# Zero products ahead of the first wait: the order of TensorE's first instructions in a pre-norm attention and ternary feed-forward block

## The chip, the cores and the metric

The kernel runs on one core of a Trainium2 chip. The time is that of the device in microseconds (us), the median of several executions; the profile is of one execution more, whose own time stands beside its span. The engines are TensorE (PE in the profile, its weight loads PEld), VectorE (DVE), ScalarE (ACT), GpSimd (POOL) and SyncE (SP), which here only issues DMAs.

## The reference

One layer on x of 4 batches by 512 tokens by 256 features: linear attention with 16 heads, and a feed-forward part with ternary weights, each behind a layer norm and added to its input.

```
Q, K = relu(proj(Wq, bq)) * decay, relu(proj(Wk, bk)) * decay      # decay = exp(-pos / n)
V = proj(Wv, bv)
KV = einsum('bhnd,bhne->bhde', K, V);  Ksum = K.sum(axis=2)
Z = 1.0 / (einsum('bhnd,bhd->bhn', Q, Ksum)[..., None] + 1e-6)
attn(x) = merge_heads(einsum('bhnd,bhde->bhne', Q, KV) * Z) @ Wo.T + bo

tq(w): s = mean(|w|) + 1e-8;  clip(round(w / s), -1, 1) * s
ffn(x) = (silu(x @ tq(W_up).T) * (x @ tq(W_gate).T)) @ tq(W_down).T

x = x + attn(layernorm(x))
x = x + ffn(layernorm(x))
```

## The kernel before, in words

The order of every engine's instructions is written out by hand, and semaphores between the engines carry the dependencies; nothing is reordered by a planner. A batch is one unit of work: four tiles of 128 tokens. Accuracy is kept by splitting float32 operands in a high and a low part (`x_hi`, `x_lo`, names end in `_hi` and `_lo`): ScalarE makes the high part, GpSimd or VectorE the low one, and TensorE multiplies high by high, high by low and low by high in float32r.

The change touches the first microseconds. SyncE loads, in this order, Wk, a first part of the constants (identity, mask, decay, bk), the first batch of x in two halves, Wq, the other biases and then the large weights and later batches. Before anything can be projected, two things have to be prepared:

- *The weights are centred*, which takes the mean of the layer norm out of the product. `mean_of_weight(n)` (line 1204) multiplies a tile of 1/256 by Wk (n = 0) or Wq (n = 1), VectorE subtracts the result (`centre_weight`, 850), ScalarE makes the high part (`high_of_weight`, 569) and GpSimd the low part (`low_of_weight`, 422).
- *x is turned* so that its features lie on the partitions. `turn_x0(j)` (line 1211) transposes one half of the first batch on TensorE by the identity in the constants; ScalarE makes the high part (`high_of_xT0`, 574) and VectorE the low part (`low_of_xT0`, 856).

`project_k` and `project_q` (`project`, line 1219) then run three passes, x_hi by w_hi (L1229), x_hi by w_lo (L1234), x_lo by w_hi (L1238). VectorE applies rstd, decay and the bias (`bias_k` L868, `bias_q` L877), and between them it normalises x itself (L842). VectorE's own order at the start is: centre Wk, statistics and variance of x, low part of x (first half), centre Wq, low part of x (second half), bias of K, normalising, bias of K, normalising, biases of Q. GpSimd's is: fill the constants in SBUF, decayed bias of K, low part of Wk, rstd, decayed bias of Q (both L391), low part of Wq, low parts of k and y.

*Zero products*: `keep_warm(n)` (line 1442) issues n matmuls of 128 rows by 512 columns over a float16 tile of zeros (`warm`) into a bank of PSUM that nobody reads until it is overwritten. They stand in several places of TensorE's order, all at line 1444. The tile is zeroed by GpSimd (line 383), its fourth instruction; `warm_zeroed` tells it. In the profile's names these products are `down<-warm`.

Of the kernel before, what the change touches and what calls it, by code (L numbers as in the profile page):

```python
# [35 lines left out]
TERNARY_EPS = 1e-8  # L36
ACT_SCALE = 1024.0
HID_SCALE = 0.5
WARM_PRODUCTS = (8, 6)
HID_BUFS = 3  # L40

ALU = mybir.AluOpType
# [59 lines left out]
def preln_block(nc, x, xT, wk, wq, wvo, w_up, w_gate, w_down, const, out):  # L102
    with ExitStack() as ctx:
# [6 lines left out]
        def sem(name):  # L110
            return ctx.enter_context(nc.semaphore(name))
# [118 lines left out]
        warm_zeroed, filled, mean_filled = sem("warm_zeroed"), sem("filled"), sem("mean_filled")  # L230
# [962 lines left out]
        def _(pe):  # L1193
# [10 lines left out]
            def mean_of_weight(n):  # L1204

                pe.wait_ge((wk_in, wq_in)[n], 16)
                for d in range(DH):
                    last = mm(mean_ps[n][:, 0:D], mean_of[:], w_raw[n][:, d], start=d == 0, stop=d == DH - 1)  # L1208
                last.then_inc(s_wmean, 1)
# [80 lines left out]
            def high_kx(i, b):  # L1290

                d = KX_ORDER[i]
                ps, f = attn_ps[d][:, 0:D], part(d, P)
                pe.wait_ge(s_y_hi, b * 2 + 2)
                pe.wait_ge(s_k_hi, b * 2 + 2)
                pe.wait_ge(s_k_lo, b * 2 + 2)
                if i:
                    pe.wait_ge(s_ksum, b + 1)
                elif b == 1:
                    pe.wait_ge(s_y2T_lo, 1)  # L1300
                elif b:
                    wait_q(pe, b, 1)
                for t in range(T):
                    mm(ps, y_hi[:, t, f], k_hi[:, t], start=t == 0, stop=False)  # L1304
                    mm(ps, y_hi[:, t, f], k_lo[:, t], start=False, stop=False)
# [127 lines left out]
            def sum_scale(n):  # L1433

                pe.wait_ge(abs_done, n + 1)
                if n < 2:
                    pe.wait_ge(s_k, 2)
                else:
                    pe.wait_ge(s_y2T_lo, DH)
                mm(scale_ps[n][:, n:n + 1], ones[:], abs_part[:, n:n + 1], start=True, stop=True).then_inc(abs_summed, 1)  # L1440

            def keep_warm(n, bank=down_ps[1], width=SEQ):
                for _ in range(n):
                    mm(bank[:, 0:width], warm[:, 0:P], warm[:, 0:width], start=True, stop=True)  # L1444

            pe.wait_ge(mean_filled, 1)
            mean_of_weight(0)
            pe.wait_ge(warm_zeroed, 1)
            keep_warm(WARM_PRODUCTS[0])
            pe.wait_ge(cst_in, 16)  # L1450
            turn_x0(0)
            turn_x0(1)
# [7 lines left out]
            sum_k(0)  # L1460
            high_kx(0, 0)
            sum_scale(0)
            keep_warm(WARM_PRODUCTS[1])
            high_kx(1, 0)
            low_kx(0, 0)
            low_kx(1, 0)
# [183 lines left out]
```

## Time and profile before

| | |
|---|---|
| time, median of 3 runs | 164.92 us (164.91 to 165.14) |
| the profiled execution's own time | 165.8 us |
| its span, first to last instruction | 164.0 us |
| TensorE (matmuls) busy | 156.1 us, 95% of the span |
| VectorE, ScalarE, GpSimd busy | 116.3 (71%), 92.0 (56%), 96.9 us (59%) |
| mean granted TensorE clock | 0.997 |
| chain that ended last, by engine | TensorE 85%, VectorE 4%, ScalarE 4%, DMA 2%, GpSimd 2% |

The span is shorter than the profiled execution's time, as it leaves out what lies ahead of the first and behind the last instruction. The busy share of TensorE counts matmuls whose ends are modelled, so a busy TensorE isn't one at its peak rate. The chain of waits is read from the last instruction back: at each step to what released it, or to the instruction ahead of it on its engine.

### The profile page before, as it was taken

The numbers are of one execution on the slowest core, as the hardware profiler recorded it, in microseconds if no ns is written. First come the engines' busy times: TensorE is split into PE (matmuls) and PEld (weight loads), VectorE is DVE, ScalarE is ACT, GpSimd is POOL, SyncE is SP. The second block draws the span as 40 slices with busy tenths as digits, with TensorE's granted clock in tenths as the row PEclk, the third lists the DMA queues.
The fourth block names the chain that finished last, engine by engine and source line by source line (L and its number), as shares of the span: only waits on it lengthen the run. The fifth ranks groups of instructions, "written<-read, shape, count | busy, mean of one in ns | idle before, by whom it ended". The sixth has DMA issues, their size and how long they took to land.

```text
span 164.0 us, 2798 instructions
## 1 busy us (share of the span) xinstructions
PE 156.1 (95%) x1014; PEld 114.8 (70%) x1014; DVE 116.3 (71%) x239; ACT 92.0 (56%) x159; POOL 96.9 (59%) x102
## 2 busy tenths in 40 slices
PE   1999999999999999999999999999999999999991
PEld 1489888988875887478876864887677657546670
DVE  0659899897998689749846796899548883355153
ACT  3147688977579935826678026370742562564630
POOL 3776969869966964794199956460252560270700
PEclk9999999999999999999999999999999999999998
DMA  4999970000000000330000030060001106003003
GB/s 158 339 414 424 412 306 2 0 4 0 2 0 2 4 0 0 64 64 4 0 2 0 4 128 0 0 126 6 0 0 79 53 0 128 2 0 132 0 0 128
DMA packets 9373, 12.24 MB, mean 75 GB/s; under 512 B 6672, under 2 KB 6672, under 8 KB 8976
## 3 DMA queue, kind: packets, MB, share of 16 engines
q1 hardware_dynamic: 9360, 12.06, 21.6%
q8 instruction: 8, 0.13, 0.3%
q14 instruction: 5, 0.04, 0.1%
HBM read 8.39 MB, written 2.10 MB: 64 GB/s over the span
## 4 chain that ended last, share of the span: by engine, by line
PE 85%; DVE 4%; ACT 4%; DMA 2%; POOL 2%; issue 1%; DVEq 1%; ACTq 0%
PE down L1418 7%; PE up L1382 7%; PE up L1386 7%; PE gate L1382 7%; PE down L1419 7%; PE gate L1386 7%; PE down L1444 4%; PE gate L1208 2%; PE bank_b L1336 2%; PE bank_a L1348 2%; DMA wk_raw<-in_wk_dram 2%; PE bank_b L1304 1%; PE bank_b L1361 1%; PE bank_b L1365 1%; PE bank_a L1304 1%; PE bank_a L1313 1%
## 5 line engine op out<-in xcount | busy, mean ns | idle before, releaser
L468 POOL TENSOR_TENSOR hid_lo<-hid,hid_hi 128x512 f16<-128x512 f32 x27 | 32.2, 1200 | 40.7 <-ACT hid_hi L655 40.7
L975 DVE SCALAR_TENSOR_TENSOR hid<-silu,hid_scale,gate 128x512 f32<-128x512 f32 x31 | 23.0, 743 | 14.3 <-PE gate L1386 8.4
L647 ACT ACTIVATE silu<-up,up_scale 128x512 f32<-128x512 f32 x32 | 22.0, 686 | 13.5 <-PE up L1386 12.7
L1418 PE MATMUL down<-qdT,hid_hi 128*128 128x256 f16 x120 | 27.7, 273 | 0.0
L1419 PE MATMUL down<-qdT,hid_lo 128*128 128x256 f16 x120 | 27.6, 272 | 0.0
L655 ACT CAST hid_hi<-hid 128x512 f16<-128x512 f32 x31 | 18.9, 617 | 12.4 <-DVE hid L975 7.4
L436 POOL TENSOR_TENSOR k_lo<-kq,k_hi 128x512 fp32r<-128x512 f32 x8 | 10.3, 1293 | 6.5 <-ACT kq L596 6.5
L1418 PEld LDWEIGHTS down<-qdT,hid_hi 128*128 128x128 f16 x120 | 11.7, 98 | 3.3 <-issue 0.5
L1419 PEld LDWEIGHTS down<-qdT,hid_lo 128*128 128x128 f16 x120 | 11.8, 98 | 2.7
L592 ACT ACTIVATE k_hi<-kq 128x512 fp32r<-128x512 f32 x8 | 5.0, 628 | 12.3 <-DVE kq L885 11.2
L827 DVE BATCH_NORM_STATS2 stats<-x_all 128x6 f32<-128x256 f32 x32 | 11.7, 413 | 0.1
L420 POOL TENSOR_TENSOR y_lo<-y,y_hi 128x512 fp32r<-128x512 f32 x8 | 10.3, 1289 | 0.2 <-ACT y_hi L567 0.2
L1382 PE MATMUL up<-rounded,quT 128*128 128x512 f16 x32 | 9.6, 381 | 0.0
L1382 PE MATMUL gate<-rounded,qgT 128*128 128x512 f16 x32 | 9.5, 380 | 0.0
L1386 PE MATMUL up<-rounded,quT 128*128 128x512 f16 x32 | 9.5, 379 | 0.0
L1386 PE MATMUL gate<-rounded,qgT 128*128 128x512 f16 x32 | 9.5, 379 | 0.0
L431 POOL TENSOR_TENSOR xT_lo<-xT_raw,xT_hi 128x512 fp32r<-128x512 f32 x6 | 8.0, 1354 | 1.6 <-ACT xT_hi L586 1.6
L461 POOL TENSOR_TENSOR xb<-x_all,cst 128x512 f32<-128x512 f32 x8 | 8.8, 1094 | 0.0
L842 DVE TENSOR_SCALAR y<-x_all,mv,rstd 128x256 f32<-128x256 f32 x20 | 8.6, 474 | 0.0
L1382 PE MATMUL gate<-y2T_even,qgT 128*128 128x512 f16 x28 | 8.4, 380 | 0.0
L1382 PE MATMUL up<-y2T_even,quT 128*128 128x512 f16 x28 | 8.4, 380 | 0.0
L1386 PE MATMUL up<-y2T_even,quT 128*128 128x512 f16 x28 | 8.3, 379 | 0.0
(217 smaller groups left out, 396.6 us busy)
## 6 DMA issues: line engine op xcount, KB each, us to landing
xT_raw<-in_xT_dram SPq DMA_DIRECT2D x3, 512.0 KB, 13.7
x_all<-in_x_dram SPq DMA_DIRECT2D x3, 512.0 KB, 14.4
out_dram<-x_all SPq DMA_DIRECT2D x3, 512.0 KB, 2.7
wu_raw<-in_w_up_dram SPq DMA_DIRECT2D x1, 1024.0 KB, 7.1
wg_raw<-in_w_gate_dram SPq DMA_DIRECT2D x1, 1024.0 KB, 9.9
wd_raw<-in_w_down_dram SPq DMA_DIRECT2D x1, 1024.0 KB, 13.1
x_all<-in_x_dram SPq DMA_DIRECT2D x2, 256.0 KB, 4.3
wvo_raw<-in_wvo_dram SPq DMA_DIRECT2D x1, 512.0 KB, 7.8
```

Of the source, the lines that this page charges most:

```text
L420: nc.gpsimd.tensor_tensor(y_lo[:, t], y[:, t], y_hi[:, t].bitcast(F32), ALU.subtract).then_inc(s_y_lo, 1)
L436: nc.gpsimd.tensor_tensor(k_lo[:, t], k[:, t], k_hi[:, t].bitcast(F32), ALU.subtract).then_inc(s_k_lo, 1)
L461: nc.gpsimd.tensor_tensor(xb[:, t], rows(x_all, b)[:, t], bo_all.unsqueeze(1).broadcast_to([P, 2, D]), ALU.add).then_inc(s_xb, 1)
L468: nc.gpsimd.tensor_tensor(hid_lo[:, i], hid[:, i], hid_hi[:, i], ALU.subtract).then_inc(s_hid_lo, 1)
L647: nc.scalar.activation(silu[:, e % 2], up_ps[e % 2][:], ACT.Silu, scale=up_scale[:]).then_inc(s_silu, 1)
L655: nc.scalar.copy(hid_hi[:, e % HID_BUFS], hid[:, e % HID_BUFS]).then_inc(s_hid_hi, 1)
L827: nc.vector.bn_stats(stats[:, t], rows(x_all, b)[:, t])
L975: nc.vector.scalar_tensor_tensor(hid[:, e % HID_BUFS], silu[:, e % 2], hid_scale[:], gate_ps[e % 2][:], ALU.mult, ALU.mult).then_inc(s_hid, 1)
L1382: mm(out_, w[:, d, part(e, P)], turned(0, d, b), start=d == 0, stop=False)
L1386: last = mm(out_, w[:, d, part(e, P)], turned(1, d, b), start=False, stop=d == DH - 1)
L1418: mm(ps, hid_hi[:, e % HID_BUFS, tok], qdT[:, e], start=e == 0 and (own or t % 2 == 0), stop=False, skip_group_check=True)
L1419: return mm(ps, hid_lo[:, e % HID_BUFS, tok], qdT[:, e], start=False, stop=e == E - 1, skip_group_check=True)
```

## The change

TensorE's first two steps change places in part, and one zero product fewer is issued: five zero products as soon as the tile is zeroed, then the mean of Wk, then two more, then the turn of x. Before, the mean of Wk came first and eight zero products behind it. The six products between `sum_scale(0)` and `high_kx(1, 0)` stay; only the constant that held their number is gone.

```diff
-WARM_PRODUCTS = (8, 6)
...
+            pe.wait_ge(warm_zeroed, 1)
+            keep_warm(5)
             pe.wait_ge(mean_filled, 1)
             mean_of_weight(0)
-            pe.wait_ge(warm_zeroed, 1)
-            keep_warm(WARM_PRODUCTS[0])
+            keep_warm(2)
             pe.wait_ge(cst_in, 16)
             turn_x0(0)
             turn_x0(1)
...
             sum_scale(0)
-            keep_warm(WARM_PRODUCTS[1])
+            keep_warm(6)
             high_kx(1, 0)
```

## Rows read from the trace of the kernel before

**Rows 1.** the chain of waits, 0 to 20 us: start us, us, what
```profile
0.72 2.64 DMA wk_raw<-in_wk_dram
...
3.49 2.04 PE gate L1208 x4
5.54 3.41 PE down L1444 x8
8.95 0.72 PE bank_a L1216 x4
9.67 0.44 PE bank_b L1216 x4
10.10 0.87 PE gate L1208 x4
...
12.55 0.89 DVE kq L868 x2
```

**Rows 2.** weight loads in order of time: start us, us, engine, line, operands
```profile
8.75 0.66 PEld L1216 LDWEIGHTS bank_a<-cst,x_all 128*128 128x128 f32 x3 [0.20 <-issue]
...
9.39 0.48 PEld L1216 LDWEIGHTS bank_b<-cst,x_all 128*128 128x128 f32 x4
```

**Rows 3.** busy time by stretch: stretch, busy of five engines, then PEclk, DMA, GB/s
```profile
5.00:6.00 1.00, 1.00 (x4) 0.36 (x3) 0.42 (x1) 0.00 (x0) 0.98 (x3) 1.00 1.06 328
```

**Rows 4.** TensorE's matmuls in order of time, idle time and releaser in brackets
```profile
14.82 0.64 PE L1234 MATMUL gate<-w_lo,xT_hi 128*128 128x256 f32 x4
...
18.63 0.39 PE L1304 MATMUL bank_b<-k_hi,y_hi 128*128 128x256 f32 x1 [0.20 <-ACT y_hi L567]
...
102.70 0.35 PE L1304 MATMUL bank_b<-k_hi,y_hi 128*128 128x256 f32 x1 [0.44 <-POOL k_lo L436]
...
102.90 0.28 PE L1305 MATMUL bank_b<-k_lo,y_hi 128*128 128x256 f32 x1
...
103.01 0.28 PE L1304 MATMUL bank_b<-k_hi,y_hi 128*128 128x256 f32 x1
```

**Rows 5.** GpSimd's instructions in order of time
```profile
0.82 0.53 POOL L383 MEMSET warm<- 128x512 f16 x1
...
8.44 1.02 POOL L411 TENSOR_TENSOR rstd<-var,minus_half 128x4 f32<-128x4 f32 x1 [0.17 <-DVE var L838]
...
9.71 1.85 POOL L391 TENSOR_SCALAR decayed_b<-cst 128x256 f32<-128x256 f32 x4
...
12.43 1.30 POOL L426 TENSOR_TENSOR w_lo<-wq_raw,w_hi 128x512 fp32r<-128x512 f32 x1 [0.86 <-ACT w_hi L572]
...
14.69 1.30 POOL L436 TENSOR_TENSOR k_lo<-kq,k_hi 128x512 fp32r<-128x512 f32 x1 [0.96 <-ACT kq L596]
...
102.42 0.82 POOL L445 TENSOR_TENSOR k_tiles<-k_pair 128x256 f32<-128x256 f32 x1
```

**Rows 6.** DMA commands on SyncE's queue: start us, us
```profile
1.64 0.90 SPq L340 DMA_DIRECT2D x_all<-in_x_dram  x2
```

**Rows 7.** DMA issues, 1.6 to 3.0 us: KB each, median us to landing
```profile
x_all<-in_x_dram SPq DMA_DIRECT2D x2, 256.0 KB, 4.3
...
wq_raw<-in_wq_dram SPq DMA_DIRECT2D x1, 256.0 KB, 4.6
```

**Rows 8.** VectorE's instructions in order of time
```profile
10.32 0.69 DVE L858 TENSOR_TENSOR xT_lo<-bank_a,xT_hi 128x512 fp32r<-128x512 f32 x1 [2.03 <-ACT xT_hi L577]
...
14.12 0.86 DVE L868 SCALAR_TENSOR_TENSOR kq<-up,decayed_rstd,decayed_b 128x256 f32<-128x256 f32 x2
...
102.24 1.15 DVE L842 TENSOR_SCALAR y<-x_all,mv,rstd 128x256 f32<-128x256 f32 x2
```

**Rows 9.** ScalarE's instructions in order of time
```profile
0.72 1.28 ACT L670 ACT_TABLE_LOAD   x1 [0.72 <-PEq L1640]
...
9.71 0.59 ACT L577 CAST xT_hi<-bank_a 128x512 fp32r<-128x512 f32 x1 [2.79 <-PE bank_a L1216]
```

**Rows 10.** line 842, 14.8 to 16.6 us: ns min/median/max, first and last start
```profile
L842 DVE TENSOR_SCALAR y<-x_all,mv,rstd x2: 402/812/1223, 14.9 to 16.1; 128x256 f32<-128x256 f32 x2
```

## The prediction, made before the changed kernel was run

> **What bounds the kernel now.** The page's busy shares come first: TensorE is busy 95% of the span, the next engine 71%, and the chain that ended last gives TensorE 85%. So an instruction order on TensorE matters only where something ahead of it is late, and I look for that place with the chain of waits in order of time, over the first 20 us [rows 1]. There the chain is TensorE's own from 3.49 us on: the mean of Wk (2.04 us), eight zero products (3.41), turning x (0.72 + 0.44), the mean of Wq (0.87), the first projection, and at 12.55 the first bias on VectorE. Nothing needs the eight products: they stand between the mean and the turn in program order only. Before 3.49 us TensorE has done nothing.
>
> The same rows show a slow stretch. Eight products of 512 columns in 3.41 us are 0.427 us each, 1.2 columns per ns, the lower of the two clock levels (1.2 and 2.4 GHz). The two means are the same four passes, 2.04 us against 0.87. The weight loads show where it ends: 0.22 us each up to 9.4, 0.12 from there on [rows 2]. So the upper level begins at about 9.3 us, 5.8 us after the first matmul. The granted-clock column says 1.00 at 5 to 6 us, inside that slow stretch [rows 3]; for this stretch I go by the durations.
>
> Behind 9.3 us TensorE is dense. In its instructions in order [rows 4] its only waits of note are 0.20 us at 18.63 (for ScalarE's y_hi) and 0.44 at 102.70 (for GpSimd). From 19 us on, whatever time the head gains is carried to the end, if the other engines come along.
>
> **The change, step by step.** (1) Five products go ahead of the wait for Wk. They need the zeroed tile: GpSimd's memset ends at 0.82 + 0.53 = 1.35 us [rows 5]. In the profile TensorE begins 0.13 us after its releaser (3.49; Wk's load ended at 0.72 + 2.64 = 3.36 [rows 1]), so they start at about 1.48 and last 5 x 0.427 = 2.13, to 3.61. They are hidden in the wait for Wk but for 0.12 us. (2) The mean of Wk moves from 3.49 to 3.61 and, still at the lower level, ends at 5.66 instead of 5.54. Behind it on VectorE, ScalarE and GpSimd, everything that waits for Wk is 0.12 late. (3) Two products instead of eight follow: 0.85 instead of 3.41, to 6.51. (4) The turn needs the two halves of x. They are issued from 1.64 us in two commands over 0.90 us, the second at about 2.1 [rows 6], and land 4.3 us later in the middle [rows 7]: about 5.9 and 6.5. No new wait comes of that. Wq, the next command at about 2.6, lands 4.6 later, at 7.2. (5) The other product counts and orders are the same; no DMA, wait or instruction of another engine is moved.
>
> Where does the clock rise? If activity from 1.48 us brings it as activity from 3.49 did, after 5.8 us, it comes at 7.3; it could come sooner or stay at 9.3 (rivals). With 7.3: the turn runs 6.51 to about 7.5 (0.72 for its slow half, less for the rest), the mean of Wq 0.87 to about 8.4, against 10.97 now. TensorE is 2.5 us ahead there. But it doesn't end there, as two engines are late next.
>
> *VectorE* [rows 8]: the variance of x comes 0.12 late, near 8.4 (its reader on GpSimd starts at 8.44 now [rows 5]). Now VectorE idles 2.03 us and starts the low part of x at 10.32, as it waits for ScalarE's high part (9.71 [rows 9]), which waits for the turn. With the turn done by 7.5 that wait is gone: low part 8.45 to 9.1, centring Wq to 9.8, second low part to 10.45. Its first bias starts at about 10.4 instead of 12.55: 2.1 us gained, not 2.5.
>
> *GpSimd* [rows 5]: rstd 8.56 (released by the variance), decayed biases 9.83 to 11.68, low part of Wq 11.67 to 12.97. Nothing here waited for the turn, only the low part of Wq waited 0.86 for ScalarE. So it gains 12.43 - 11.67 = 0.76 and no more. TensorE reads that result in the second pass of the first Wq projection, now at 14.82 [rows 4], 1.09 after the 13.73 at which it is ready. With TensorE 2 us ahead this slack is used up: the pass can start at about 13.05, a gain of 1.77, and TensorE idles some 0.7 us before it. *That is what is late next.*
>
> One more term: VectorE's normalising of x and GpSimd block each other. One such instruction took 1223 ns where the next took 402 [rows 10]; GpSimd ran the low part of k beside it, 14.69 to 15.99 [rows 5], and it ended just behind that. Now the first two, at 11.2 us, meet the decayed biases. Where this happens elsewhere, the two engines take turns: at 102.24 one of two normalising instructions ran at once, GpSimd's next (102.42) took 0.82, and the pair was done in 1.15 [rows 5, 8]. I take 0.1 to 0.2 us for GpSimd's chain: the pass at 13.2, a gain of 1.6.
>
> From there TensorE is dense up to 18.63. Its 0.20 us of waiting for y_hi there falls away as far as ScalarE is ahead; ScalarE has been without a gap since the first bias, so it is 2.1 less what the normalising costs it ahead. The total is between 1.6 and 1.6 + 0.20, at most 2.0 if the blocking costs nothing: I take 1.75. Everything after 19 us moves by this. None of the waits in that stretch is for a load: its start is set by VectorE and GpSimd.
>
> Against the profiled execution (span 164.0, its time 165.8) the sum is span 162.25, time 164.05. The median of the timed runs is 164.92, 0.9 below the profiled time, so the forecast for the median is 164.92 - 1.75 = 163.2.
>
> A rule speaks against it. The Trainium skill, "SBUF — State Buffer", section "Who interferes with whom", says that VectorE in its two-port modes and GpSimd share one port pair as an exclusive lock, and whoever started first keeps the other out for a whole instruction. The 1223 ns agree; 102.24 shows the lock changing hands between two GpSimd instructions that follow each other at once. If it didn't, rival 3 would hold.
>
> **The rivals.** (1) *The rise stays at 9.3 us*, as if it didn't depend on when TensorE began. For it: nothing in the profile shows what released it. The turn then takes about 1.76 (twice 0.88 for eight, estimated from 0.44 for four at the upper level), to 8.27; half of the mean of Wq is slow (1.03), the rest 0.43: done 9.74, 1.23 ahead of now. GpSimd's 12.97 is then no bound (14.82 - 1.23 = 13.59). Time 164.92 - 1.23 = 163.7. (2) *It rises before the mean of Wk ends*, at 4.5 say: the mean then ends near 5.05, the chain of Wk is 0.5 early instead of 0.12 late, though the variance still waits for x until 6.5. Gain about 2.3: 162.6. (3) *GpSimd keeps the lock through its row of instructions*: the first normalising waits from 11.2 until the low part of Wq is nearly done (12.7), the pair ends at 13.6, the next bias starts there instead of at 14.12 [rows 8], and ScalarE is only 0.6 ahead: 164.3. (4) *TensorE isn't ready at 1.48*: if the first product starts at 3.4, the mean ends 2 us late, the low part of Wq comes at about 14.9, and nothing is gained: 164.9. Against it: ScalarE starts at 0.72, released by TensorE's sequencer [rows 9], so that sequencer is running by then. (5) *Slower: the clock falls again in the new idle stretch* of 0.7 us before 13.05. If it then takes 5.8 us to return, as at the start, TensorE does 2.9 us of full-rate work in 5.8: 1.75 gained, 2.9 lost, 166.1. It decides the sign from 3.5 us at the lower level on. Against it: behind the 0.44 us of waiting at 102.70 the passes of 256 columns start 0.11 apart (102.90, 103.01), the upper level [rows 4].
>
> **How the numbers follow.** Forecast (162.9 to 163.4) 0.50; rival 1 0.17; rival 2 0.10; rival 3 0.08; rival 4 0.08; rival 5 0.07. Forecast and rivals 1 and 2 hold 0.77; with rival 3 it is 0.85, so the range is 162.6 to 164.3. A change of 0.2% (0.33 us) is about what this kernel's runs can tell from none: faster is 0.50 + 0.17 + 0.10 + 0.08 = 0.85, same 0.08 (rival 4), slower 0.07 (rival 5).
>
> **What would show it.** Five products from about 1.5 us; the mean of Wk ending within 0.2 us of 5.66; fast weight loads before 9.3; the turn done before 8; the first bias at 10.3 to 10.6; GpSimd's low part of Wq without a gap ahead of it, and TensorE's second Wq pass waiting for it near 13.1; the wait at 18.63 replaced by none, that instruction at 16.8 to 17.0, and all after it shifted alike. I am wrong in the mechanism if the mean of Wk ends later than 6.0, if that second pass doesn't wait, or if passes after 13 us run at half rate.

## The result, and the profile after

The changed kernel takes 164.30 us (median of 9, 163.61 to 164.50). The kernel before was timed more often beside it and came out at 165.18 (9 runs, 164.88 to 165.89). The ratio is 0.9933, 95% interval 0.9912 to 0.9955: 1.1 us faster, the distance of the means (165.24 and 164.14); the medians are 0.88 apart. The forecast was 1.75 us faster and 163.2, so the time lies at the very top of the range of 162.6 to 164.3, and the gain is two thirds of the one forecast. That it lies inside is luck: two later measurements of the same kernel gave 164.59 and 164.64 (below). Of all timed executions one, of 167.52 us in e2 below, was in a slower state of the chip and is left out of its ratio. The profiled execution took 164.5, its span 162.7 against 164.0.

The head of the page after, by its span, its busy times and the engines' shares of the chain:

```profile
span 162.7 us, 2796 instructions
...
PE 156.0 (96%) x1013; PEld 114.1 (70%) x1013; DVE 116.6 (72%) x239; ACT 92.2 (57%) x159; POOL 96.7 (59%) x102
...
PE 82%; DVE 6%; DMA 3%; ACT 3%; POOL 2%; issue 1%; SPq 1%; DVEq 1%; ACTq 0%
```

TensorE's busy time is the same (156.1 before), and 1.3 us of waiting around it is gone. TensorE's instructions in order, from the start to the instruction that [rows 4] show at 18.63 (line numbers are one lower than before, L1303 is L1304 there):

```profile
1.40 2.32 PE L1443 MATMUL down<-warm 128*128 128x512 f16 x5 [1.40 <-POOL warm L382]
3.59 1.94 PE L1207 MATMUL gate<-wk_raw,mean_of 128*128 128x256 f32 x4
5.37 0.60 PE L1443 MATMUL down<-warm 128*128 128x512 f16 x2
6.15 0.63 PE L1215 MATMUL bank_a<-cst,x_all 128*128 128x128 f32 x4 [0.19 <-DMA x_all<-in_x_dram]
6.86 0.66 PE L1215 MATMUL bank_b<-cst,x_all 128*128 128x128 f32 x4
...
12.89 0.74 PE L1233 MATMUL gate<-w_lo,xT_hi 128*128 128x256 f32 x4 [0.23 <-POOL w_lo L425]
...
16.39 0.74 PE L1286 MATMUL down<-k_lo,ones_r 128*128 128x256 f32 x4 [0.37 <-POOL k_lo L435]
17.42 0.39 PE L1303 MATMUL bank_b<-k_hi,y_hi 128*128 128x256 f32 x1 [0.30 <-ACT y_hi L566]
```

The head went as forecast: five products from 1.40 us, the mean of Wk from 3.59. The turn is over by 7.5 instead of 10.1. But the last row, forecast at 16.8 to 17.0 with no wait in front of it, comes at 17.42 and waits 0.30 us for ScalarE, longer than before. The chain of waits names what stands between (start, us, what):

```profile
2.11 4.71 DMA x_all<-in_x_dram
...
6.86 0.66 PE bank_b L1215 x4
7.52 1.13 PE gate L1207 x4
8.65 0.47 PE up L1228 x4
...
10.22 0.88 DVE kq L867 x2
11.10 0.51 DVE y L841
11.61 0.02 issue
11.63 1.36 DVE y L841
12.99 0.80 DVE kq L867 x2
```

Against [rows 1] the load of x has taken the place of TensorE's own work at the front, and one normalising instruction of VectorE, 1.36 us long, stands between the first and the second bias. The first bias is 2.33 us earlier than before (12.55), the second starts at 12.91 and is 1.21 us earlier (14.12 in [rows 8]), and 1.21 is what is left at 17.42. On TensorE the pass on the low part of Wq is 1.93 us earlier than before (12.89, 14.82 in [rows 4]); 0.72 of that is lost behind it, and most of the loss (0.53) lies ahead of the pass at 16.39, which waits for GpSimd's second low part of k. That one waits for ScalarE and, through it, for the second bias. GpSimd's instructions in order, against [rows 5], show the other side:

```profile
9.71 1.85 POOL L390 TENSOR_SCALAR decayed_b<-cst 128x256 f32<-128x256 f32 x4
11.52 1.32 POOL L425 TENSOR_TENSOR w_lo<-wq_raw,w_hi 128x512 fp32r<-128x512 f32 x1
12.80 1.34 POOL L435 TENSOR_TENSOR k_lo<-kq,k_hi 128x512 fp32r<-128x512 f32 x1
15.04 1.29 POOL L435 TENSOR_TENSOR k_lo<-kq,k_hi 128x512 fp32r<-128x512 f32 x1 [0.90 <-ACT kq L595]
```

The low part of Wq starts at 11.52 with no gap ahead of it, as forecast (11.67). The normalising instruction asks for its turn 0.1 us later, and ends behind it.

### The profile page after: what moved, and what is told of

The parts are those of the page before. It is cut to its first block, busy times and chain, and to the rows that moved or that the text cites. A ratio compares the mean times of both kernels' runs of the same rounds, so it can differ in the third digit from the quotient of the medians.

```text
span 162.7 us, 2796 instructions
## 1 busy us (share of the span) xinstructions
PE 156.0 (96%) x1013; PEld 114.1 (70%) x1013; DVE 116.6 (72%) x239; ACT 92.2 (57%) x159; POOL 96.7 (59%) x102
## 4 chain that ended last, share of the span: by engine, by line
PE 82%; DVE 6%; DMA 3%; ACT 3%; POOL 2%; issue 1%; SPq 1%; DVEq 1%; ACTq 0%
PE up L1381 7%; PE down L1417 7%; PE gate L1381 7%; PE down L1418 7%; PE up L1385 7%; PE gate L1385 7%; DMA x_all<-in_x_dram 3%; PE bank_b L1335 2%; PE bank_a L1347 2%; PE down L1443 2%; DVE y L841 2%; PE bank_b L1303 1%; PE bank_b L1360 1%; PE bank_b L1364 1%; PE bank_a L1303 1%; PE bank_a L1312 1%
## 5 line engine op out<-in xcount | busy, mean ns | idle before, releaser
L841 DVE TENSOR_SCALAR y<-x_all,mv,rstd 128x256 f32<-128x256 f32 x20 | 9.1, 499 | 0.0
L1381 PE MATMUL gate<-y2T_even,qgT 128*128 128x512 f16 x28 | 8.4, 380 | 0.0
L1381 PE MATMUL up<-y2T_even,quT 128*128 128x512 f16 x28 | 8.4, 380 | 0.0
L1385 PE MATMUL gate<-y2T_even,qgT 128*128 128x512 f16 x28 | 8.3, 379 | 0.0
## 6 DMA issues: line engine op xcount, KB each, us to landing
wd_raw<-in_w_down_dram SPq DMA_DIRECT2D x1, 1024.0 KB, 13.2
```

The lines of the kernel that those rows point to most:

```text
L841: last = nc.vector.tensor_scalar(dst[:, t], rows(x_all, b)[:, t], mv[:, t, 0:1], rstd[:, t:t + 1], ALU.subtract, ALU.mult)
L1381: mm(out_, w[:, d, part(e, P)], turned(0, d, b), start=d == 0, stop=False)
L1385: last = mm(out_, w[:, d, part(e, P)], turned(1, d, b), start=False, stop=d == DH - 1)
```

## The experiments

Theory P: the head now gives 2.3 us, and the port that VectorE's normalising shares with GpSimd (the lock of the prediction) takes 1 us of it back, in the executions in which the low part of Wq comes first. Its rivals: GpSimd's own row of instructions sets the time (Q), the loads set it (L), and the place of the clock's rise sets it (C, and theories A, B and K on what moves that place). Theory R is that the removal of products pays by itself. Ratios are against the kernel before, timed beside each (medians 165.18 to 165.58); spans are of one traced execution each; "rise" is where the weight loads become fast, as in [rows 2]; "high_kx" is the start of the instruction that [rows 4] show at 18.63; the last column is the difference of the two. Each trace also keeps a record of the granted clock, which opens within about 0.2 us of the place given as the rise. The ratios are those on record; the quotient of the medians differs from them by up to 0.002, so a difference of that size between two rows shows nothing.

| kernel | products ahead + behind | other edit | median us | ratio (95% interval) | rise, about | high_kx | span | span less high_kx |
|---|---|---|---|---|---|---|---|---|
| before | 0 + 8 | | 165.18 | 1 | 9.3 | 18.63 | 164.0 | 145.4 |
| before, second trace | 0 + 8 | | 165.12 (one) | | 7.5 | 17.98 | 163.3 | 145.3 |
| changed | 5 + 2 | | 164.30 | 0.9933 (0.9912 to 0.9955) | 5.2 | 17.42 | 162.7 | 145.3 |
| changed, second trace | 5 + 2 | | 164.59 | 0.9938 (0.9913 to 0.9963) | 6.6 to 6.7 | 17.85 | 163.1 | 145.3 |
| changed, third trace | 5 + 2 | | 164.64 (one) | | 7.7 | 17.55 | 162.8 | 145.3 |
| e2 | 0 + 2 | | 164.85 | 0.9953 (0.9933 to 0.9973) | 6.7 | 16.52 | 162.0 | 145.5 |
| e3 | 5 + 8 | | 165.05 | 0.9994 (0.9966 to 1.0021) | 6.9 | 17.89 | 163.2 | 145.3 |
| e5 | 5 + 0 | | 163.74 | 0.9905 (0.9870 to 0.9939) | 10.9 | 18.32 | 163.6 | 145.3 |
| e11 | 0 + 0 | | 165.06 | 0.9986 (0.9958 to 1.0013) | 9.8 | 17.89 | 163.2 | 145.3 |
| e4 | 5 + 2 | low part of Wq first | 164.11 | 0.9923 (0.9899 to 0.9946) | 6.8 | 16.86 | 162.2 | 145.3 |
| e7 | 5 + 2 | low part of Wq waits | 164.26 | 0.9925 (0.9903 to 0.9947) | 7.4 | 17.06 | 162.4 | 145.3 |
| e10 | 5 + 2 | GpSimd's row split | 164.38 | 0.9936 (0.9914 to 0.9958) | 6.2 | 16.19 | 162.6 | 146.4 |
| e9 | 5 + 2 | normalising first | 163.84 | 0.9898 (0.9876 to 0.9920) | 6.9 | 16.60 | 162.1 | 145.5 |
| e12 | 5 + 0 | normalising first | 163.70 | 0.9898 (0.9873 to 0.9923) | 4.8 | 16.33 | 161.8 | 145.5 |

The last column is the first finding: but for e10, everything behind that one instruction takes 145.3 to 145.5 us in every trace. What the head gains by 19 us is what the kernel gains.

**The changed kernel twice more.** No edit.

> The changed kernel once more, unaltered, for the spread between executions. In the profiled one the second normalising instruction of VectorE (line 841) started 0.1 us behind GpSimd's low part of Wq and took 1.36 us. Theory P (the port lock decides, and by a hair): the nine times shown, 163.61 to 164.5, are two outcomes some 0.7 us apart, and another execution may show either: that pair of instructions in about 1 us with high_kx near 16.6 and a span near 161.9, or in about 2 us with high_kx at 17.4 and a span of 162.6. Theory C (the moment of the clock's rise decides): the spans differ with the place of the rise, and the pair takes 2 us in either.

> The changed kernel a third time, one look: both its traces so far show the normalising pair blocked for about 1 us (spans 162.7 and 163.1). Theory P: an execution of the low cluster (span 162.2 or less) shows the pair done in about 1 us and high_kx at 16.5 to 16.8; one of the high cluster shows it blocked again.

VectorE's normalising pair in the first, the second and then the third trace (count, shortest, middle and longest in ns, first and last start):

```profile
L841 DVE TENSOR_SCALAR y<-x_all,mv,rstd x2: 692/1025/1358, 11.0 to 11.6; 128x256 f32<-128x256 f32 x2
```
```profile
L841 DVE TENSOR_SCALAR y<-x_all,mv,rstd x2: 664/1011/1358, 11.5 to 12.1; 128x256 f32<-128x256 f32 x2
```
```profile
L841 DVE TENSOR_SCALAR y<-x_all,mv,rstd x2: 569/968/1366, 11.3 to 11.8; 128x256 f32<-128x256 f32 x2
```

All three traces show the long one (1358, 1358, 1366 ns). The 21 times of the first two sets lie in two groups: 8 at 163.49 to 164.04 and 13 at 164.30 to 165.20. The clock's rise was at 5.2, 6.7 and 7.7 us in the three traces, and their spans (162.7, 163.1, 162.8) don't follow it: the pair is blocked wherever the rise lies. Part of the spread inside the upper group is the load of x (L). In the second trace the turn starts at 6.76 instead of 6.15, with TensorE waiting for x, and high_kx is 0.43 us later.

All three traces are of the upper group, so that the low group is the lock won is inferred from other kernels below and not seen in this one. Nor is it shown what decides who wins. The mean granted clock of each execution, which is on record, goes with the groups: 1.000 in all eight of the low group, 0.995 to 0.999 in eight of the thirteen of the upper. In the traces that read below 1.000 the low stretch lies behind TensorE's last matmul (before: 0.50 from 163 us on), where it costs nothing; but the place of the rise, which isn't known for an execution without a trace, may still be what makes VectorE early or late.

**Two behind and none ahead (e2).**

```diff
-            pe.wait_ge(warm_zeroed, 1)
-            keep_warm(5)
             pe.wait_ge(mean_filled, 1)
             mean_of_weight(0)
+            pe.wait_ge(warm_zeroed, 1)
             keep_warm(2)
```

> No products ahead of the mean of Wk, two behind it. Theory A (the clock rises earlier because TensorE begins earlier): without the five the mean runs 3.49 to 5.53 at the lower level, the two products to 6.4, the turn and most of the mean of Wq at the lower level too; rise at about 9.3 as before the change, first bias near 11.1 (before 12.55, changed 10.22), span 162.7 to 163.1, ratio to before about 0.994. Theory B (the rise doesn't hang on the five products): rise near 5.3 as in the changed kernel, first bias near 10.2 and every row within 0.2 us of the changed kernel.

The rise came at 6.7 us, neither at 9.3 nor at 5.3, and the first bias at 10.14. Its ratio is between those of before and changed, and its interval overlaps the changed kernel's. Its times lie in two groups as well, three at 163.76 to 163.98 and eight at 164.63 to 165.00, and its trace is one of the low group. It shows the lock won. VectorE, then GpSimd:

```profile
10.93 0.96 DVE L841 TENSOR_SCALAR y<-x_all,mv,rstd 128x256 f32<-128x256 f32 x2
11.81 0.86 DVE L867 SCALAR_TENSOR_TENSOR kq<-up,decayed_rstd,decayed_b 128x256 f32<-128x256 f32 x2
```
```profile
9.86 1.88 POOL L390 TENSOR_SCALAR decayed_b<-cst 128x256 f32<-128x256 f32 x4
11.71 1.32 POOL L425 TENSOR_TENSOR w_lo<-wq_raw,w_hi 128x512 fp32r<-128x512 f32 x1
```

Here the second of the pair starts at 11.33, ahead of the low part of Wq at 11.71. The pair takes 0.96 us instead of 1.97, the second bias starts at 11.81 instead of 12.91, and high_kx at 16.52 instead of 17.42, with TensorE waiting 0.63 us for the low part of Wq and for nothing else. The first bias was hardly earlier (10.14 against 10.22). What differs is its distance from GpSimd's row: 0.28 us behind the start of the decayed biases here, 0.51, 0.55 and 0.62 in the three traces of the changed kernel, where the first bias waited for TensorE (and in the first of them GpSimd's row is 0.15 us earlier than here). The blocking isn't gone in e2, it has moved: the second normalising pair takes 1.89 us from 12.59, where it holds up nothing that TensorE waits for.

**Five ahead and eight behind (e3).**

```diff
             mean_of_weight(0)
-            keep_warm(2)
+            keep_warm(8)
```

> Five products ahead of the mean of Wk and all eight behind it. Theory A (early rise pays by itself): rise near 5.2, the eight take about 1.8 instead of 3.41 us, turn from about 7.2, done by 8.1, first bias near 10.5; span 162.7 to 163.0, nearly all of the gain with no product removed. Theory R (the removal of six products pays): the turn starts no earlier than 8.5 and the span stays within 0.4 us of the kernel before, 163.6 to 164.0.

Rise at 6.9, turn from 7.87, first bias at 11.35: neither theory's numbers, and the times show no gain that the interval could tell from none (0.9994). The five ahead pay nothing that shows while eight stand behind the mean.

**Five ahead and none behind (e5), none at all (e11).**

```diff
             mean_of_weight(0)
-            keep_warm(2)
```

> Five products ahead of the mean of Wk, none behind it. In both traces of the changed kernel TensorE waits 0.2 us for x in front of the turn. Theory L (the load of x sets the turn): the two products fill time that would be idle; turn, first bias (10.2 to 10.7) and ratio to before (0.992 to 0.995) stay as in the changed kernel. Theory K (the two are needed for the clock to rise in time): the turn or the mean of Wq runs at the lower level, first bias 0.4 us or more later, ratio 0.997 or above.

> No products ahead of the turn at all. Theory R (the removal pays, and the five ahead of the mean do nothing that shows): cluster and ratio as with five ahead and none behind, 0.988 to 0.994, lowest times near 163.4. Theory A (the five bring the clock's rise forward): the rise falls after 9 us in most executions, first bias at 11 us or later, ratio 0.996 to 1.003 with some executions slower than the kernel before.

Both theories, L and K, hold for e5, each in a part of the executions: five of its seven times are 163.26 to 164.06, two are 165.26 and 165.42, and the trace is one of the latter, with TensorE's weight loads slow until about 10.9 us:

```profile
10.63 0.77 PEld L1233 LDWEIGHTS up<-w_lo,xT_hi 128*128 128x128 f32 x4
11.33 0.55 PEld L1237 LDWEIGHTS up<-w_hi,xT_lo 128*128 128x128 f32 x4
```

In the same trace TensorE waits 0.78 us for x in front of the turn. In e11 two of twelve times are below 164 and ten at 164.94 to 166.05, the rise at 9.8, and the ratio, 0.9986, is that of no gain. So with none behind the mean the five ahead are worth 0.8% (0.9905 against 0.9986, the intervals don't meet), with two behind not more than the intervals can tell apart (0.9933 against 0.9953), with eight behind nothing. That they bring the rise forward on the whole is likely from this, but not settled: the rise of single traces lies at 9.3, 7.5, 6.7 and 9.8 without them and at 4.8 to 10.9 with them.

**The low part of Wq first (e4), or held back (e7).** Both take the collision away, from either side.

```diff
+            low_of_weight(1)
             pool.wait_ge(bqo_in, 16)
             decay_biases(1)
-            low_of_weight(1)
```
```diff
             decay_biases(1)
+            pool.wait_ge(s_y, 1)
             low_of_weight(1)
```

> The changed kernel with GpSimd's low part of Wq put ahead of its decayed biases of Q. Theory P (the port lock between VectorE's normalising and GpSimd's low part of Wq costs the gain between the first bias, 2.33 us, and high_kx, 1.21 us): the low part of Wq runs from about 10.2 to 11.5, the pair of normalising instructions ends near 12.2 instead of 12.99, second bias near 12.2, high_kx near 16.8, span about 162.0. Rival Q (TensorE's wait of 0.23 us for that low part, and GpSimd's own length, set it): the wait goes, but high_kx moves by 0.25 at most, span 162.4 to 162.7.

> The changed kernel with GpSimd's low part of Wq held back until VectorE's first pair of normalising instructions is done. Theory P (the port lock, won or lost from one execution to the next, makes the two clusters of times): the pair takes about 1 us in every execution; second bias near 12.0 to 12.3, TensorE's wait for that low part grows from 0.2 to about 0.7 us, high_kx near 16.9, one cluster of times within 0.7 us, span 161.9 to 162.4. Rival Q (TensorE's wait for the low part sets it): the added wait is paid in full, span 163.0 to 163.4.

In e4 the second bias starts at 12.25 and high_kx at 16.86, against 16.8 forecast by P; the wait for the low part of Wq is gone, and TensorE waits for the second low part of k instead. In e7 the wait for the low part of Wq grew from 0.23 to 0.75, and yet high_kx came earlier, at 17.06, as P said; by Q it would have been paid in full. One row of TensorE each, e4's and then e7's (e7's lines are numbered as before the change):

```profile
16.28 0.74 PE L1286 MATMUL down<-k_lo,ones_r 128*128 128x256 f32 x4 [0.82 <-POOL k_lo L435]
```
```profile
13.63 0.74 PE L1234 MATMUL gate<-w_lo,xT_hi 128*128 128x256 f32 x4 [0.75 <-POOL w_lo L425]
```

Each has one group of times, 163.93 to 164.55 and 163.99 to 164.47, six apiece. The upper group of the changed kernel is gone, and so are its best times; both edits put a wait for GpSimd in its place, 0.82 and 0.75 us above. By their medians and intervals neither is told apart from the changed kernel. Q falls as the main cause.

**GpSimd's row split (e10).** ScalarE's sum over W_up is also put behind the second high part of y.

```diff
-            pool.wait_ge(bqo_in, 16)
-            decay_biases(1)
             low_of_weight(1)
+            pool.wait_ge(bqo_in, 16)
+            decay_biases(1, range(0, 2))
             low_of_k(0, 0)
             low_of_k(1, 0)
+            decay_biases(1, range(2, T))
...
-                dve.wait_ge(s_b_decayed, 2)
+                dve.wait_ge(s_b_decayed, 2 + j if b == 0 else 3)
...
-            sum_abs(0, wu_raw)
             high_of_y(1, 0)
+            sum_abs(0, wu_raw)
```

> The changed kernel with GpSimd in the order low part of Wq, decayed biases of Q for tiles 0 and 1, both low parts of k, decayed biases for tiles 2 and 3, and on ScalarE the second high part of y ahead of the sum over W_up. With the low part of Wq first, TensorE waited 0.82 us for the second low part of k (ready 16.23). Theory G (GpSimd's row up to that low part is the bound once the port lock is out of the way): it is ready near 15.7, high_kx near 16.3, span 161.5 to 161.8, ratio to before about 0.989. Rival (the second bias of Q, now behind two more instructions, holds up the sums over q): high_kx earlier but the rows from 19 us on as with the low part first, span 162.1.

High_kx came at 16.19, earlier than in any other kernel, and the rival took it back: the second bias of Q on VectorE waits for the two decayed biases that were put off.

```profile
16.51 0.88 DVE L877 SCALAR_TENSOR_TENSOR kq<-gate,decayed_rstd,decayed_b 128x256 f32<-128x256 f32 x2 [1.42 <-POOL decayed_b L390]
```

Span less high_kx is 146.4 here and nowhere else; the kernel is no faster than the changed one.

**The kernel before, once more.** No edit.

> The kernel before once more, for the place of the clock's rise: in its first trace it was at 9.3 us, 5.8 us after the first matmul; in the kernels with five products ahead at 5.3 to 7.0, and with two behind and none ahead near 6.7. Theory A (a fixed time from the first activity): 9.3 again. Theory B (it falls anywhere within some us, from one execution to the next, whatever starts when): another place, 6 to 9 us, and a span of 163.2 to 164.4 that is the smaller the earlier it is.

```profile
7.30 0.15 PEld L1444 LDWEIGHTS down<-warm 128*128 128x128 f16 x1 [0.28 <-issue]
7.70 0.32 PEld L1444 LDWEIGHTS down<-warm 128*128 128x128 f16 x2 [0.25 <-issue]
8.13 0.57 PEld L1216 LDWEIGHTS bank_a<-cst,x_all 128*128 128x128 f32 x4
```

The loads of the products follow each other by 0.43 us up to 7.30, by 0.40 to 7.70 and by 0.2 from there on, so the rise is at about 7.5, among the eight products, 1.8 us earlier than in [rows 2]. The span is 163.3, high_kx 17.98. So the trace on which the prediction rests was a late one: of the 66 timed executions of the kernel before (164.88 to 166.22) 54 are shorter than its 165.8, and its span is 0.7 us longer than this one.

**The normalising pair first (e9, and e12 with none behind the mean).** VectorE and ScalarE:

```diff
-            bias_k(0, 0)
             norm1_first(0)
+            bias_k(0, 0)
...
+            high_of_y(0, 0)
             high_of_k(0, 0)
             relu_k(0, 0)
-            high_of_y(0, 0)
```

> The changed kernel with VectorE's first pair of normalising instructions ahead of the first bias of K, and on ScalarE its high part ahead of k's: the pair then starts near 10.1, among GpSimd's decayed biases and over a microsecond ahead of the low part of Wq, so it can't lose the port to that. Theory P (the lock, won or lost, makes the changed kernel's two clusters): the pair takes 0.9 to 1.2 us, second bias near 11.9, TensorE's wait for the low part of Wq 0.6 us, high_kx at 16.5, one cluster of times at 163.4 to 164.0, ratio to before 0.989 to 0.991. Rival (the place of the clock's rise makes the clusters): two clusters 0.7 us apart as in the changed kernel, ratio near 0.994.

> The order with the normalising pair first, five products ahead of the mean of Wk and none behind. With none behind, five of seven executions of the changed kernel took 163.3 to 164.1 and two 165.3 to 165.4, and the trace of one of the two had its rise at 10.6 us. Theory K (without the two behind, the rise comes late in some executions): again a part of the executions 1.5 us above the rest, median near 163.5, ratio 0.988 to 0.992. Rival (the two late ones were the lock): one cluster near 163.5.

VectorE in e9, and then TensorE there:

```profile
10.16 0.90 DVE L841 TENSOR_SCALAR y<-x_all,mv,rstd 128x256 f32<-128x256 f32 x2
10.98 1.64 DVE L867 SCALAR_TENSOR_TENSOR kq<-up,decayed_rstd,decayed_b 128x256 f32<-128x256 f32 x4
```
```profile
13.16 0.74 PE L1233 MATMUL gate<-w_lo,xT_hi 128*128 128x256 f32 x4 [0.42 <-POOL w_lo L425]
...
16.60 0.32 PE L1303 MATMUL bank_b<-k_hi,y_hi 128*128 128x256 f32 x1
```

The pair takes 0.90 us, the wait for y_hi is gone, and high_kx is at 16.60, though the rise was at 6.9 us, 1.7 later than in the first trace of the changed kernel. Five of six times lie within 163.59 to 163.88 and one at 164.38. The median is 163.84, ratio 0.9898, against 0.9933 and 0.9938 for the changed kernel. The intervals overlap a little, the medians are 0.5 to 0.8 us apart, and against the kernel before it is a clear gain of about 1%, the size that the forecast had. The executions of e9 read a granted clock of 0.996 to 1.000, and five of the six lie within 0.3 us whichever they read: with the collision taken away the clock alone doesn't make two groups, though six executions are few. Here too the blocking has moved to the second pair (2.02 us from 12.55), where it holds up nothing that TensorE waits for. E12 is as fast (0.9898). The late executions that theory K asked for weren't among its six, one group at 163.38 to 164.48; after e5 that is too few to rule them out.

## Why the prediction was right or wrong

The sign is right and the time is inside the range, this by luck; the size of the gain is wrong. By its steps:

- *Five products hidden in the wait for Wk:* right. They start at 1.40 (1.48 forecast) and the mean of Wk at 3.59 (3.61). Its end came at 5.53 and not 5.66, as the rise already fell into its last part; in the changed kernel's other two traces VectorE begins behind it at 5.75 and 5.71, against 5.57 in the first.
- *Two products, turn, no new wait for x:* wrong by little. The halves of x landed at about 6.0 and 6.8 instead of 5.9 and 6.5 (2.1 and 4.3 make 6.4), and TensorE waited 0.19 us for the first and again for the second. The load of x is in the chain now.
- *The rise at 7.3:* it was 5.2, and it isn't a number of the kernel: 5.2, 6.7 and 7.7 in three traces of the same one. It cost nothing here, since VectorE and the load of x are late next anyway.
- *The first bias at 10.4:* 10.22. *GpSimd's low part of Wq at 11.67 without a gap, TensorE's pass at 13.05 to 13.2 behind it:* 11.52 and 12.89, with the wait that was forecast as new, if shorter (0.23 us instead of some 0.7).
- *The blocking of normalising and GpSimd, 0.1 to 0.2 us, on GpSimd's chain:* this is the step that failed. It was 1.0 us (1.97 for the pair against 0.96 in e2), and it fell on VectorE's side; GpSimd lost nothing (decayed biases 1.85 as before). Second bias, high part of k, the sum over W_up and high part of y on ScalarE all come behind it, and the wait at 18.63, which was to vanish, grew to 0.30. The two engines do take turns, as I read from [rows 5, 8], but only where VectorE asks first: the first of the pair got in between two decayed biases (692 ns), the second came 0.1 us behind the low part of Wq and sat it out. I took the size from the case that was won (102.24), though the lost one, 1223 ns, stood in [rows 10], and did not ask by how much it is won: by the forecast's own times the second of the pair was due near 11.6 (10.4 + 0.8 + 0.4) and the low part of Wq at 11.67, too close to call. E2 won by 0.38 us, the changed kernel lost by 0.09. Rival 3 was this mechanism at its worst (0.6 us gained; 14.12 less 13.6 makes 0.5). One half of it happened, and 1.2 us were left. That rival 3's 164.3 is also the median measured is chance, as it too was taken from 164.92.
- *The sum taken from 164.92:* wrong as well. The sum was made on a trace that took 165.8, and I took the 0.9 between the two for an offset of the profile. There is none: every execution on record takes about 1.8 us longer than its span, the profiled one too (164.0 and 165.8). It was a late execution: its span is 0.7 us longer than that of the second trace of before, whose rise came 1.8 us earlier, in the very stretch that the change takes out. Against that one the changed kernel's first trace is 0.6 us ahead, not 1.3; the sets of times say 1.1.
- *That all behind 19 us moves alike:* right, 145.3 to 145.5 us in all kernels but e10.

Rivals 1, 2, 4 and 5 didn't decide. The rise in the first trace (5.2) came ahead of the mean's end, as rival 2 had it, but brought that end forward by 0.13 us only; TensorE was ready at 1.40; passes behind 13 us run at the upper level in every trace, after waits of up to 0.82 us. None of the three signs named for a wrong mechanism came, as none of them looks at VectorE's pair.

The Trainium skill, "SBUF — State Buffer", section "Who interferes with whom", adds that the order of issue decides who blocks, not the kind of instruction. The two traces agree: in e2 the second of the pair starts ahead of the low part of Wq (11.33, 11.71) and takes 565 ns, in the changed kernel behind it (11.61, 11.52) and takes 1358.

## What to carry to other kernels

When a stall ahead of several engines goes, each of them moves by its own amount, and instructions that never met now meet: list the pairs that share a port at their new times, with the margin by which each is first, and expect a margin below a few tenths of a us to go either way from one execution to the next. Before a sum is made on one trace, set that trace's own time against the other times of the same kernel: if it is off by more than the effect looked for, find out in which stretch, for that stretch may be the one that the change touches. Fix the order, if both orders cost the same elsewhere: putting the normalising first (e9) brought high_kx from 17.42 to 16.60.

## What the runs showed of the hardware

The lower clock level lasts to a different point from one execution to the next: 9.3 and 7.5 us in two traces of the kernel before, 5.2 to 7.7 in three of the changed one, and in e11 to 9.8, 6.2 us after the first matmul. The granted-clock column reads 1.00 through all of it ([rows 3] for before), so the place is read from the durations. The trace's own record of the clock opens close to the rise: at 9.4 and 7.7 us in the two traces of before, at 5.3, 6.7 and 7.7 in those of the changed kernel.

GpSimd seems to give the port back about a quarter of a us before its record ends: the blocked instruction of the changed kernel began at 11.61 and took 1358 ns where a free one takes 400 (e9's shortest of the pair), so it ran from about 12.57, while the record of the low part of Wq ends at 11.52 + 1.32 = 12.84. The first of the pair in e3 (from 12.14, 1002 ns, record of GpSimd to 12.99) and in e11 (from 12.03, 1108 ns, to 12.98) give 0.25 and 0.24 us in the same way. This is worked out from the records, not measured by itself, and the profile calls GpSimd's spans rough, so it may be the record that is long.
